# A selective scan whose products VectorE takes straight from PSUM, without GpSimd, without filler matmuls, and with a new order of turns

## The chip, the cores and the metric

One Trainium2 chip, all 8 cores. Each core works on 2 of the 16 batch rows and no core talks to another. The metric is the device time of the slowest core in microseconds (us).

## The reference, cut to what matters

Two decoder layers on `x` (16, 256, 128) with a context of 1601 rows. Six sublayers run one after another; each is followed by a residual add and a layer norm:

```python
x = layernorm(x + L0_attn(x))        # stage A: windowed + latent attention
x = layernorm(x + L0_xattn(x, ctx))  # stage B: slot attention with a GRU, 3 rounds
x = layernorm(x + L0_ffn(x))         # stage C: 16-head attention, value/output mixed from 8 experts
x = layernorm(x + L1_attn(x))        # stage D: selective scan
x = layernorm(x + L1_xattn(ctx, x))  # stage E: 8-head attention over 1857 rows
x = layernorm(x + L1_ffn(x))         # stage F: one expert of 8 per row
```

The part that the change rewrites is stage D. With 256 inner channels and 16 states per channel it is

```python
h = selu(x @ W_in + b_in); delta = softplus(h @ W_delta + b_delta)
Bm = h @ W_B + b_B; Cm = h @ W_C + b_C; A = -exp(A_log)
s[t] = exp(delta[t] * A) * s[t-1] + delta[t] * Bm[t] * h[t]     # per channel and state
y[t] = sum over the 16 states of s[t] * Cm[t]
out = (y + h * D_param) @ W_out + b_out
```

All arithmetic is float32, except that `Bm` and `Cm` are spread over the partitions by bf16 matmuls of a three-way split.

## The kernel before, in words

The two batch rows of a core are two independent sequences, called p (first) and q (second) here. `sequence(seq)` makes, for each of them and for each engine, a generator that issues one small group of instructions per step (`yield`) and waits by hand-placed semaphores. `weave` interleaves the generators of an engine in an order that is written out as a string in `TURNS`: "p2 q1" means two steps of p, then one of q. Each engine has its own string, and within an engine all instructions run strictly in that order, so an instruction that waits holds up everything behind it, of the other sequence too. A letter `h` or `k` is the late context work of p or q, `s` is weight set-up, and `w` is a filler matmul: `warm_tensor` (line 1378) issues 490 single 128x128 matmuls of the identity into an unused piece of PSUM, of 2 passes each; their result is never read.

Each sequence owns four PSUM banks. In stage C, `c_pool` has GpSimd multiply 8 tiles of 128x2048 for the values (line 1580) and 6 for the outputs (line 1596) per sequence; VectorE sums them (lines 1424, 1446) and makes the other 2 output products itself (line 1460). A value product needs that the sum two before it is done; the first output product needs head 7, and product 5 needs head 15. Between them run the 16 heads: scores (TensorE, line 1345), maxima (VectorE, 1487), exponentials (ScalarE, 1544), transposes (TensorE, 1356), copy (ScalarE, 1552), product with the values (TensorE, 1364), scaling (ScalarE, 1557).

Stage D works in 4 chunks (c) of 4 states, with 2 halves of the channels (j). For every pair of states k, TensorE spreads two rows of `Bm` over all partitions (line 1629, into bank 1), ScalarE copies them to SBUF (`d_rows`, line 1780), and GpSimd multiplies four of them by `delta*h` into the state buffer `s[j]` (`d_pool`, line 1826). ScalarE makes the decays `dA[j]` by 4 exponentials (line 1809). VectorE runs the recurrence over 128x1024 in place (line 1745), then multiplies the states by the spread rows of `Cm`, read from PSUM bank 0 (`d_read`, line 1769); these rows come by line 1661. TensorE adds the products of four states into bank 2 (`d_sums`, line 1683, 4 passes of 512 columns). A new product by GpSimd into `s[j]` waits for the last read of that buffer.

In the order of before, q leads p through stages B and C and p leads q from stage D on.

Of the kernel before, what the change touches and what calls it, by code (L numbers as in the profile page):

```python
# [20 lines left out]
KEEP_WARM = (490, 0)  # L21
# [20 lines left out]
    "vector":  # L42
# [13 lines left out]
    "scalar":  # L56
# [8 lines left out]
    "pool":  # L65
        "p2 q2 h1 k1 p1 q1 p1 q1 p1 q1 p1 q1 p1 q1 p2 q2 h2 k2 q6 p6 q3 p2 q2 p4 q1 p3 q3 p2 q2 p2 q2 p2 q2 p2 q2",
# [44 lines left out]
def build(nc, w, out, known):  # L111
# [4 lines left out]
    with ctx:  # L116
# [365 lines left out]
        def sequence(seq):  # L482
# [1117 lines left out]
            class StageD:  # L1600
                def __init__(self):
                    c = Carve()
                    self.h = c(DJ, S)
                    self.dt = c(DJ, S)
                    self.dh = c(DJ, S)
                    self.dA = [c(NC_, S) for _ in range(2)]
                    self.B = [c(NC_, S) for _ in range(2)]
                    self.s = [c(NC_, S) for _ in range(DJ)]
                    early = Carve(c.at)
                    self.yc = c(DJ, NC_, S)  # L1610
                    self.lo = early(DJ, S)
                    self.hi = early(DJ, S)
                    self.a = early(DJ, S)
                    self.bc = early(S)
                    self.part = early(S)
                    self.y = self.lo
# [3 lines left out]
            def d_rows_tensor(pe, c):  # L1620

                for h in range(NC_ // 2):
                    k = NC_ // 2 * c + h
                    yield
                    if k == 0:
                        pe.wait_ge(*at("setup.sel3"))
                    pe.wait_ge(*at("D.bc3" if k == 0 else f"D.B{k - 1}"))
                    for n in range(2):
                        m = pe.matmul(pc[:, 1, S * n:S * n + S], d_sel[:, 2 * k + n, :], d_bc3[:, :], start=True, stop=True)
                    m.then_inc(*done("tensor", f"D.b_p{k}"))  # L1630

            def d_tensor(pe):
# [22 lines left out]
                yield from d_rows_tensor(pe, 0)  # L1655
                for c in range(DS // NC_):
                    for r in range(2):
# [5 lines left out]
                        if r == 0 and c + 1 < DS // NC_:  # L1663
                            yield from d_rows_tensor(pe, c + 1)
# [21 lines left out]
            def d_vector(v):  # L1686
# [51 lines left out]
                for b in range(2):  # L1738
                    mark(v, "vector", v.memset(z.dA[b][:, :, 0:1], 0.0), f"D.start{b}")
                for c in range(DS // NC_):  # L1740
                    for j in range(DJ):
                        yield
                        v.wait_ge(*at(f"D.dbu{c}{j}"))
                        v.wait_ge(*at(f"D.dA{c}{j}"))
                        mark(v, "vector", v.tensor_tensor_scan(z.s[j].rearrange("p n t -> p (n t)"), z.dA[j].rearrange("p n t -> p (n t)"),  # L1745
                                                               z.s[j].rearrange("p n t -> p (n t)"), 0.0, ALU.mult, ALU.add), f"D.s{c}{j}")
                        yield
                        d_read(v, c, 0, j)
                    for j in range(DJ):
                        yield  # L1750
                        d_read(v, c, 1, j)
# [9 lines left out]

            def d_read(v, c, r, j):
# [6 lines left out]
                mark(v, "vector", v.tensor_tensor(z.yc[:, j, 2 * r:2 * r + 2, :], z.s[j][:, 2 * r:2 * r + 2, :], pc[:, 0, :].rearrange("p (n t) -> p n t", t=S), ALU.mult),  # L1769
                     f"D.yc{c}{r}{j}")  # L1770

            def d_rows(a, c):

                for h in range(NC_ // 2):
                    k = NC_ // 2 * c + h
                    yield
                    a.wait_ge(*at(f"D.b_p{k}"))
                    if c >= 2:
                        a.wait_ge(*at(f"D.dbu{c - 2}1"))
                    mark(a, "scalar", a.activation(SD.B[c % 2][:, 2 * h:2 * h + 2, :].rearrange("p n t -> p (n t)"), pc[:, 1, :], ACT.Copy), f"D.B{k}")  # L1780
# [699 lines left out]
```

## Time and profile before

| what | value |
|---|---|
| median of 3 runs | 856.49 us |
| the profiled execution's own time | 857.41 us |
| span of its slowest core (core 5) | 855.3 us |
| spans of all cores | 847.0 to 855.3 us |
| busy share of the span | TensorE 88%, VectorE 65%, ScalarE 45%, GpSimd 24% |
| mean granted TensorE clock, core 5 | 0.930 |

The stages of core 5 lie about at 0 to 121 us (A), 121 to 286 (B, of the later sequence), 241 to 430 (C), 430 to 541 (D), 541 to 817 (E) and 817 to 855 (F). Busy times include overlapping passes, so a busy TensorE is not a TensorE at its peak. The granted clock is 1.0 at 2.4 GHz and 0.5 at 1.2 GHz; a mean between them says how much of the stretch was spent at either.

### The profile page before, as it was taken

The numbers are of one execution on the slowest core, as the hardware profiler recorded it, in microseconds if no ns is written. First come the engines' busy times: TensorE is split into PE (matmuls) and PEld (weight loads), VectorE is DVE, ScalarE is ACT, GpSimd is POOL, SyncE is SP. The second block draws the span as 40 slices with busy tenths as digits, with TensorE's granted clock in tenths as the row PEclk, the third lists the DMA queues.
The fourth block names the chain that finished last, engine by engine and source line by source line (L and its number), as shares of the span: only waits on it lengthen the run. The fifth ranks groups of instructions, "written<-read, shape, count | busy, mean of one in ns | idle before, by whom it ended". The sixth has DMA issues, their size and how long they took to land.

```text
span 855.3 us, 13252 instructions; the slowest of 8 cores (847.0 to 855.3 us)
## 1 busy us (share of the span) xinstructions
PE 749.9 (88%) x5124; PEld 560.4 (66%) x5124; DVE 559.8 (65%) x1212; ACT 381.1 (45%) x903; POOL 208.3 (24%) x94
## 2 busy tenths in 40 slices
PE   4779899999896889997778888899999999999855
PEld 3546688889786678887767554455665665666632
DVE  5686568566588776779987678864545445444386
ACT  1214446566662547761126241255445446447500
POOL 2113232000019298999107442000000000000000
PEclk9787759999999899999899999999999999999975
DMA  5730000000000000000000000000000000000000
GB/s 135 188 99 1 2 1 1 2 1 1 2 1 1 1 2 1 2 1 1 1 2 1 1 1 0 0 2 1 2 1 1 2 1 1 2 1 2 1 2 10
DMA packets 20921, 10.09 MB, mean 12 GB/s; under 512 B 5806, under 2 KB 20604, under 8 KB 20860
## 3 DMA queue, kind: packets, MB, share of 16 engines
q1 hardware_dynamic: 20860, 9.26, 4.3%
q8 instruction: 40, 0.66, 0.3%
q14 instruction: 21, 0.17, 0.1%
HBM read 9.00 MB, written 0.26 MB: 11 GB/s over the span
## 4 chain that ended last, share of the span: by engine, by line
PE 61%; DVE 19%; ACT 7%; issue 7%; POOL 5%; SPq 1%; DMA 0%; DVEq 0%; ACTq 0%; POOLq 0%
PE ps L1981 7%; PE ps L1967 7%; PE ps L1952 7%; PE ps L995 4%; PE ps L986 4%; PE ps L1915 3%; PE ps L1899 3%; PE ps L631 3%; POOL area L1596 3%; PE ps L714 2%; PE ps L1683 2%; PE ps L1364 2%; DVE area L1460 2%; PE ps L1384 2%; DVE area L1745 2%
## 5 line engine op out<-in xcount | busy, mean ns | idle before, releaser
L1384 PE MATMUL ps<-ident 128*128 128x128 f32 x980 | 124.6, 279 | 0.0
L2081 DVE CUSTOM_DVE_ANT_0 area<-ps,area 128x512 f32<-128x512 f32 (+1 forms) x128 | 81.7, 684 | 61.2 <-PE ps L1952 61.1
L1384 PEld LDWEIGHTS ps<-ident 128*128 128x128 f32 x980 | 118.9, 195 | 4.1 <-issue 2.6
L2183 ACT ACTIVATE area<-ps 128x512 f32<-128x512 f32 (+1 forms) x128 | 71.8, 570 | 102.2 <-PE ps L1967 102.0
L1580 POOL TENSOR_TENSOR area<-area 128x2048 f32<-128x2048 f32 x16 | 71.8, 4516 | 135.3 <-DVE area L1478 131.8
L1967 PEld LDWEIGHTS ps<-ident,area 128*128 128x128 f32 x480 | 52.5, 141 | 45.9 <-issue 23.9
L1967 PE MATMUL ps<-ident,area 128*128 128x128 f32 x480 | 75.8, 283 | 3.1 <-ACT area L2174 1.7
L1981 PE MATMUL ps<-area 128*64 128x128 f32 (+1 forms) x960 | 78.3, 284 | 0.1
L1952 PE MATMUL ps<-area 64*128 64x512 f32 (+1 forms) x256 | 64.5, 593 | 1.9 <-DVE area L2081 1.3
L1981 PEld LDWEIGHTS ps<-area 128*64 128x64 f32 (+1 forms) x960 | 50.1, 135 | 23.6 <-issue 16.7
L1826 POOL TENSOR_TENSOR area<-area 128x1024 f32<-128x1024 f32 x16 | 41.5, 2622 | 76.5 <-DVE area L1734 42.8
L1596 POOL TENSOR_TENSOR area<-area 128x2048 f32<-128x2048 f32 x12 | 57.7, 4846 | 6.6 <-issue 4.0
L2174 ACT ACTIVATE area<-area 128x1857 f32<-128x1857 f32 x32 | 58.8, 1839 | 0.2
L1745 DVE TENSOR_TENSOR_SCAN area<-area 128x1024 f32<-128x1024 f32 x16 | 43.2, 2715 | 12.2 <-ACT area L1809 9.7
L1240 ACT ACTIVATE area<-ps,area 128x256 f32<-128x256 f32 (+1 forms) x78 | 36.4, 474 | 28.0 <-DVE area L1186 27.9
L1544 ACT ACTIVATE c_prob<-ps,area 128x256 f32<-128x256 f32 x64 | 30.1, 482 | 30.2 <-DVE area L1487 30.0
L986 PE MATMUL ps<-area 128*128 128x256 f32 (+1 forms) x156 | 40.6, 384 | 2.5 <-DVE area L1195 1.5
L995 PEld LDWEIGHTS ps<-area 128*128 128x128 f32 (+1 forms) x312 | 40.3, 191 | 3.1 <-DVE area L1178 0.6
L1364 PE MATMUL ps<-area 128*128 128x64 f32 x256 | 34.0, 277 | 9.3 <-ACT area L1552 9.2
L995 PE MATMUL ps<-area 128*128 128x129 f32 (+1 forms) x312 | 41.5, 275 | 0.1
L932 POOL TENSOR_TENSOR area<-area 96x1024 f32<-96x1024 f32 (+1 forms) x12 | 21.0, 1750 | 83.8 <-DVE area L742 83.8
L1926 DVE COPY area<-ps 128x512 f32<-128x512 f32 (+2 forms) x30 | 16.2, 556 | 38.0 <-PE ps L1915 38.0
(350 smaller groups left out, 1399.3 us busy)
## 6 DMA issues: line engine op xcount, KB each, us to landing
area<-in_ctx SPq DMA_DIRECT2D x4, 768.0 KB
kvT<-in_L_ffn_Wq SPq DMA_DIRECT2D x1, 512.0 KB, 4.3
kvT<-in_L_ffn_Wk SPq DMA_DIRECT2D x1, 512.0 KB, 5.6
e_wkv<-in_L_xattn_w_kv SPq DMA_DIRECT2D x1, 512.0 KB, 4.1
f_we<-in_L_ffn_We SPq DMA_DIRECT2D x1, 512.0 KB
e_mask<-in_mask_BxS_bf SPq DMA_DIRECT2D x2, 200.1 KB, 5.8
X<-in_x SPq DMA_DIRECT2D x2, 128.0 KB, 3.5
kvT<-in_L_ffn_Wv SPq DMA_DIRECT2D x1, 256.0 KB, 5.6
```

The lines of the kernel that those rows point to most:

```text
L986: o = pe.matmul(B_SCORES[g % 2][0:rows(m), S * (m % 2):S * (m % 2) + S], z.pT[:, P * m:P * m + rows(m)], z.qk, start=True, stop=True)
L995: o = pe.matmul(pa[:, 1, S * j:S * j + P + 1], z.att[0:rows(m), m % B_RING, P * j:P * j + P], z.pw[0:rows(m), m % B_RING, :], start=m == 0 ...
L1384: pe.matmul(ph[:, S:S + P], ident[:, :], ident[:, :], start=True, stop=True)
L1580: mark(g, "pool", g.tensor_tensor(z.e[n % 2].rearrange("p (h d e) -> p h d e", h=4, e=CE), over(z.mix[:, i, 4 * j:4 * j + 4, :].unsqueeze( ...
L1596: mark(g, "pool", g.tensor_tensor(to, weights, heads, ALU.mult), f"C.prodo{n}")
L1745: mark(v, "vector", v.tensor_tensor_scan(z.s[j].rearrange("p n t -> p (n t)"), z.dA[j].rearrange("p n t -> p (n t)"), z.s[j].rearrange("p ...
L1952: m = pe.matmul(pf[:, r, 0:hi - lo], SE.qT[64 * r:64 * r + 64, p, P * i:P * i + P], SE.kT[64 * r:64 * r + 64, lo:hi], start=True, stop=True)
L1967: m = pe.transpose(ph[0:erows(t), P * (2 * (t % 2) + r):P * (2 * (t % 2) + r) + P], SE.s[n % 2][:, r, P * t:P * t + erows(t)], ident[:, :])
L1981: m = pe.matmul(pf[64 * r:64 * r + 64, 2, P * i:P * i + P], SE.v[0:erows(t), t, 64 * r:64 * r + 64], SE.pT[g % E_RING][0:erows(t), t % 2, ...
L2081: mark(v, "vector", v.tensor_tensor_reduce(out=z.s[n % 2][:, r, lo:hi], in0=pf[:, r, 0:hi - lo], in1=z.neg[:, lo:hi], scale=1.0, scalar=z. ...
L2174: mark(a, "scalar", a.activation(z.s[n % 2][:, r, :], z.s[n % 2][:, r, :], ACT.Exp, bias=z.nmx[:, n, r:r + 1], accum_out=z.rs[:, n, r:r + ...
L2183: mark(a, "scalar", a.activation(z.pT[g % E_RING][0:q, 0:len(t), :, :].rearrange("p t r q -> p (t r q)"), ph[0:q, 0:2 * P * len(t)], ACT.C ...
```

## The change

1. `KEEP_WARM` goes from 490 to 0: no filler matmul is left.
2. Stage D: `d_rows` (ScalarE copies) and `d_pool` (GpSimd products) are gone. VectorE multiplies `delta*h` by the spread `Bm` rows straight from PSUM, two states at a time (`d_driven`). There are two sets of state buffers, used in turn by even and odd chunks, so the products of the next chunk can be made while this one is read. TensorE spreads the rows of `Bm` pair by pair instead of two pairs at a time.
3. All strings of `TURNS` are new. They are too long to show. Read step by step they say: p now leads through the last round of stage B and enters stage C first, when TensorE has done that round for both sequences; q's own end of stage B stands among p's first steps of stage C (before, 12 us of stage C stood inside the other's stage B on TensorE, and the later end of B came after four heads of the earlier C). GpSimd's value products start with p's six, then q's six. In stage D p starts, q then overtakes it, and q leads from there to the end.

```diff
-KEEP_WARM = (490, 0)
+KEEP_WARM = (0, 0)
...
-                    self.B = [c(NC_, S) for _ in range(2)]
-                    self.s = [c(NC_, S) for _ in range(DJ)]
+                    self.s = [[c(NC_, S) for _ in range(DJ)] for _ in range(2)]
...
+            def d_rows_tensor(pe, k):
+                yield
+                if k == 0:
+                    pe.wait_ge(*at("setup.sel3"))
+                pe.wait_ge(*at("D.bc3" if k == 0 else f"D.dbu{k - 1}1"))
...
-                        if r == 0 and c + 1 < DS // NC_:
-                            yield from d_rows_tensor(pe, c + 1)
+                        if c + 1 < DS // NC_:
+                            yield from d_rows_tensor(pe, 2 * c + 2 + r)
...
+                for k in range(NC_ // 2):
+                    yield
+                    d_driven(v, k)
                 for c in range(DS // NC_):
+                    more = c + 1 < DS // NC_
+                    yield
+                    d_scan(v, c, 0)
+                    if more:
+                        yield
+                        d_driven(v, 2 * c + 2)
+                    yield
+                    d_scan(v, c, 1)
+                    yield
+                    d_read(v, c, 0, 0)
+                    yield
+                    d_read(v, c, 0, 1)
+                    if more:
+                        yield
+                        d_driven(v, 2 * c + 3)
+                    yield
+                    d_read(v, c, 1, 0)
+                    yield
+                    d_read(v, c, 1, 1)
...
+            def d_driven(v, k):
+                z = SD
+                c, h = divmod(k, NC_ // 2)
+                v.wait_ge(*at(f"D.b_p{k}"))
+                for j in range(DJ):
+                    mark(v, "vector", v.tensor_tensor(z.s[c % 2][j][:, 2 * h:2 * h + 2, :], over(z.dh[:, j:j + 1, :], [P, 2, S]),
+                                                      pc[:, 1, :].rearrange("p (n t) -> p n t", t=S), ALU.mult), f"D.dbu{k}{j}")
...
-            def d_rows(a, c):
...
-            def d_pool(g):
...
-                "pool": lambda g: chain(a_pool(g), c_pool(g), d_pool(g)),
+                "pool": lambda g: chain(a_pool(g), c_pool(g)),
```

## Rows read from the trace of the kernel before

**Rows 1.** The page: the chain that ended last, by engine.
```profile
PE 61%; DVE 19%; ACT 7%; issue 7%; POOL 5%; SPq 1%; DMA 0%; DVEq 0%; ACTq 0%; POOLq 0%
```

**Rows 2.** Busy time by stretch (length; PE, PEld, DVE, ACT, POOL; granted clock; DMA).
```profile
44.00:128.00 84.00, 72.32 (x405) 54.50 (x404) 55.31 (x142) 30.87 (x63) 23.99 (x12) 0.70 0.08 22
132.00:250.00 118.00, 113.46 (x730) 100.78 (x729) 80.15 (x214) 74.79 (x236) 5.04 (x2) 1.00 0.00 1
...
299.00:409.00 110.00, 96.59 (x796) 87.08 (x796) 85.89 (x85) 57.30 (x200) 101.91 (x22) 0.98 0.00 1
409.00:447.00 38.00, 31.16 (x220) 27.66 (x220) 33.09 (x70) 6.89 (x14) 0.00 (x0) 0.96 0.00 1
447.00:536.00 89.00, 74.64 (x406) 52.18 (x406) 68.26 (x67) 35.48 (x81) 41.50 (x16) 0.92 0.00 1
536.00:548.00 12.00, 10.38 (x38) 5.28 (x37) 10.69 (x44) 3.04 (x10) 0.00 (x0) 1.00 0.00 0
548.00:800.00 252.00, 247.93 (x1966) 156.30 (x1964) 122.12 (x358) 132.51 (x205) 0.00 (x0) 1.00 0.01 1
```

**Rows 3.** The same stretches, instructions of line 1384 alone (the filler matmuls).
```profile
132.00:250.00 118.00, 15.46 (x116) 15.04 (x116) 1.00 0.00 1
...
299.00:409.00 110.00, 43.27 (x336) 39.97 (x336) 0.98 0.00 1
409.00:447.00 38.00, 17.08 (x130) 16.32 (x130) 0.96 0.00 1
447.00:536.00 89.00, 33.54 (x271) 32.80 (x270) 0.92 0.00 1
```

**Rows 4.** Timeline of GpSimd in stage C (start, length; idle before and releaser).
```profile
253.71 22.52 POOL L1580 TENSOR_TENSOR area<-area 128x2048 f32<-128x2048 f32 x5 [116.60 <-DVE area L1478]
...
298.62 13.41 POOL L1580 TENSOR_TENSOR area<-area 128x2048 f32<-128x2048 f32 x3 [15.22 <-DVE area L1478]
...
386.60 21.91 POOL L1596 TENSOR_TENSOR area<-area 128x2048 f32<-128x2048 f32 x4 [1.86 <-ACT area L1557]
```

**Rows 5.** Timeline of VectorE while GpSimd works: line 1150, then lines 1745 and 1769.
```profile
272.43 4.09 DVE L1150 TENSOR_TENSOR area<-area 128x256 f32<-128x256 f32 x1
...
467.43 4.27 DVE L1745 TENSOR_TENSOR_SCAN area<-area 128x1024 f32<-128x1024 f32 x1 [2.36 <-ACT area L1809]
...
474.40 1.25 DVE L1769 TENSOR_TENSOR area<-area,ps 128x512 f32<-128x512 f32 x2
...
515.49 4.46 DVE L1745 TENSOR_TENSOR_SCAN area<-area 128x1024 f32<-128x1024 f32 x2
```

**Rows 6.** Stage D's operations, one line each (ns min/median/max, first and last start).
```profile
L1745 DVE TENSOR_TENSOR_SCAN area<-area x16: 2259/2284/4437, 451.1 to 530.6; 128x1024 f32<-128x1024 f32 x16
L1769 DVE TENSOR_TENSOR area<-area,ps x32: 653/679/690, 455.0 to 535.0; 128x512 f32<-128x512 f32 x32
L1826 POOL TENSOR_TENSOR area<-area x16: 2340/2354/4357, 447.2 to 524.2; 128x1024 f32<-128x1024 f32 x16
L1683 PE MATMUL ps<-area,ident x64: 591/593/1220, 460.0 to 537.1; 128*128 128x512 f32 x64
```

**Rows 7.** Timeline of TensorE: stage A (clock low, then high), then the sums of D.
```profile
66.84 2.73 PE L714 MATMUL ps<-area 96*96 96x9 f32 x16 [0.90 <-ACT area L874]
...
74.69 1.45 PE L714 MATMUL ps<-area 96*96 96x9 f32 x16
...
481.72 3.60 PE L1683 MATMUL ps<-area,ident 128*128 128x512 f32 x8
```

**Rows 8.** Timeline of VectorE: p's delta*h, and stage E's first maximum.
```profile
446.37 0.69 DVE L1734 TENSOR_TENSOR area<-area 128x512 f32<-128x512 f32 x1
...
548.33 0.68 DVE L2081 CUSTOM_DVE_ANT_0 area<-ps,area 128x512 f32<-128x512 f32 x1
```

**Rows 9.** Who waited for whom, 447 to 536 us (us in total, times, longest).
```profile
DVE area L1769 <- PE ps L1661: 8.0, 5, 2.3
```

**Rows 10.** The page, costliest groups: the recurrence (busy, mean ns; idle before, releaser).
```profile
L1745 DVE TENSOR_TENSOR_SCAN area<-area 128x1024 f32<-128x1024 f32 x16 | 43.2, 2715 | 12.2 <-ACT area L1809 9.7
```

More of the change, by code:

```diff
@@ L28 @@
         "p2 q2 h1 k1 p1 q1 p1 q2 p2 q1 p1 q1 p1 q1 s2 p1 s2 q1 p1 q1 p1 s1 p1 q1 s2 p1 q1 p2 q1 s1 q2 s4 p2 q1 p1 q2 p3 "
[13 rows of a table removed]
[12 rows of a table added]
     "vector":
         "p2 q2 p2 q1 p1 q1 p1 q2 p1 q2 p2 q1 p2 q2 p2 q1 p1 q1 p1 q1 s1 q1 s4 p2 q1 p1 q1 s1 p1 q1 p2 q1 p1 s1 q2 p1 s1 "
[12 rows of a table removed]
-    "scalar":
[8 rows of a table removed]
[13 rows of a table added]
+    "scalar":
[9 rows of a table added]
     "pool":
-        "p2 q2 h1 k1 p1 q1 p1 q1 p1 q1 p1 q1 p1 q1 p2 q2 h2 k2 q6 p6 q3 p2 q2 p4 q1 p3 q3 p2 q2 p2 q2 p2 q2 p2 q2",
+        "p2 q2 h1 k1 p1 q1 p1 q1 p1 q1 p1 q1 p1 q1 p2 q2 h2 k2 p6 q6 p2 q2 p2 q1 p1 q1 p1 q2 p2 q2",
 }
@@ L1618, in sequence @@
             SD = StageD()
[L1620 to L1630, printed above, removed]
+            def d_rows_tensor(pe, k):
[3 more added lines that the diff above has]
+                pe.wait_ge(*at("D.bc3" if k == 0 else f"D.dbu{k - 1}1"))
+                for n in range(2):
+                    m = pe.matmul(pc[:, 1, S * n:S * n + S], d_sel[:, 2 * k + n, :], d_bc3[:, :], start=True, stop=True)
+                m.then_inc(*done("tensor", f"D.b_p{k}"))
             def d_tensor(pe):
@@ L1655, in d_tensor @@
                 yield from d_rows_tensor(pe, 0)
+                yield from d_rows_tensor(pe, 1)
                 for c in range(DS // NC_):
@@ L1739, in d_vector @@
                     mark(v, "vector", v.memset(z.dA[b][:, :, 0:1], 0.0), f"D.start{b}")
+                for k in range(NC_ // 2):
+                    yield
+                    d_driven(v, k)
                 for c in range(DS // NC_):
-                    for j in range(DJ):
+                    more = c + 1 < DS // NC_
+                    yield
+                    d_scan(v, c, 0)
+                    if more:
                         yield
[L1743 to L1746, printed above, removed]
-                        yield
[L1748 to L1751, printed above, removed]
+                        d_driven(v, 2 * c + 2)
[6 more added lines that the diff above has]
+                    if more:
+                        yield
+                        d_driven(v, 2 * c + 3)
[3 more added lines that the diff above has]
+                    d_read(v, c, 1, 1)
                 yield
@@ L1760, in d_vector, with d_scan @@
                 yield from norm_vector_2(v, "D", res, X)
+            def d_driven(v, k):
[5 more added lines that the diff above has]
+                                                      pc[:, 1, :].rearrange("p (n t) -> p n t", t=S), ALU.mult), f"D.dbu{k}{j}")
+            def d_scan(v, c, j):
+                z = SD
+                state = z.s[c % 2][j].rearrange("p n t -> p (n t)")
+                v.wait_ge(*at(f"D.dbu{2 * c + 1}{j}"))
+                v.wait_ge(*at(f"D.dA{c}{j}"))
+                mark(v, "vector", v.tensor_tensor_scan(state, z.dA[j].rearrange("p n t -> p (n t)"), state, 0.0, ALU.mult, ALU.add), f"D.s{c}{j}")
             def d_read(v, c, r, j):
@@ L1768, in d_read @@
                 v.wait_ge(*at(f"D.s{c}{j}"))
-                mark(v, "vector", v.tensor_tensor(z.yc[:, j, 2 * r:2 * r + 2, :], z.s[j][:, 2 * r:2 * r + 2, :], pc[:, 0, :].rearrange("p (n t) -> p n t", t=S), ALU.mult),
+                mark(v, "vector", v.tensor_tensor(z.yc[:, j, 2 * r:2 * r + 2, :], z.s[c % 2][j][:, 2 * r:2 * r + 2, :], pc[:, 0, :].rearrange("p (n t) -> p n t", t=S), ALU.mult),
                      f"D.yc{c}{r}{j}")
-            def d_rows(a, c):
[L1774 to L1780, printed above, removed]
             def d_scalar(a):
@@ L1795, in d_scalar @@
                 yield
-                yield from d_rows(a, 0)
                 for c in range(DS // NC_):
-                    if c + 1 < DS // NC_:
-                        yield from d_rows(a, c + 1)
                     for j in range(DJ):
@@ L1812, in d_scalar @@
                 yield from norm_scalar(a, "D")
-            def d_pool(g):
-                z = SD
-                for c in range(DS // NC_):
-                    for j in range(DJ):
-                        yield
-                        if j == 0:
-                            g.wait_ge(*at(f"D.B{NC_ // 2 * c + NC_ // 2 - 1}"))
-                        if c == 0 and j == 0:
-                            g.wait_ge(*at("D.dh"))
-                        if c >= 1:
-                            g.wait_ge(*at(f"D.yc{c - 1}1{j}"))
-                        mark(g, "pool", g.tensor_tensor(z.s[j], over(z.dh[:, j:j + 1, :], [P, NC_, S]), z.B[c % 2], ALU.mult), f"D.dbu{c}{j}")
             e_mask8 = sb(f"e_mask8{seq}", [P, SC], U8)
```

67 rows, old and new, of the table TURNS are left out of this document.

## The prediction, made before the changed kernel was run

> **What bounds the kernel now.** I read the chain that ended last first [rows 1]: TensorE has 61% of it, VectorE 19%, GpSimd 5%. That is an average over stages with different limits, so next come the busy times by stretch [rows 2] and the filler matmuls' share of them [rows 3].
>
> Stage B (132 to 250) is full on TensorE, 113.5 us of 118, of which 15.5 are filler. Stage C (299 to 409) has GpSimd busy 101.9 us of 110, and TensorE 96.6, of which 43.3 are filler: only 53.3 us are its own work. GpSimd's timeline [rows 4] shows the same as a queue: 28 products of 128x2048 from 253.7 to 408.5, 4.50 us each where they run back to back (22.52 for 5), with one large hole, 15.2 us in which the later sequence's picks were not ready. The end of stage C and the head of D (409 to 447) are VectorE's, 33.1 us busy of 38. Stage D's scan (447 to 536) has VectorE busy 68.3 of 89, TensorE 74.6 with 33.5 filler (41.1 own), GpSimd 41.5. Stage E (548 to 800) is TensorE's alone, 247.9 of 252; the change leaves its work alone.
>
> A second fact decides how to cost D [rows 5, 6]. A recurrence takes 2.26 us alone but up to 4.44; the one at 467.43 took 4.27. GpSimd's product has a minimum of 2.34 and a maximum of 4.36. So GpSimd and VectorE take turns there: the later waits for the earlier to end. The small product of line 1150 in stage C took 4.09 us, where half the elements of line 1769's 0.68 us would take about 0.4. The reads of line 1769, whose second operand lies in PSUM, stay between 653 and 690 ns whether GpSimd works or not. Mean over minimum, the 16 recurrences carry (2.72 - 2.26) x 16 = 7.3 us of such waiting [rows 10].
>
> **Stage D, worked as VectorE's own ledger.** Before, from p's `delta*h` at 446.4 to the first maximum of stage E at 548.3, are 101.9 us [rows 8]. After, I add what VectorE must do from that `delta*h` to the last read of the later sequence:
>
> - 32 products from PSUM. No such line exists yet; the nearest is line 1769, same shape, same kinds of operands, 0.679 us alone. Back to back two take 1.25, so each costs 0.57 to 0.68 of the engine; I take 0.61: 19.5 us (bounds 18.2 and 21.7).
> - 32 reads, unchanged, 19.5 us.
> - 16 recurrences without GpSimd in the way: two take 4.46, so 2.23 each: 35.7 us (36.2 at the minimum latency).
> - What is left of the other sequence's head (split of the rows, bias, absolute value, `delta`, `delta*h`): about 3.7 us, from 68.3 minus 43.2 and 20.5 for recurrences and reads, less p's first norm steps.
> - q, now ahead, goes through its norm, its latent norm, two key copies and the mask before p's last read: of the 10.7 us busy in 536 to 548 [rows 2] about 7.8.
> - Waits. Now they are 12.2 us ahead of the recurrences, 9.7 of them for the decays [rows 10], and 8.0 for spread rows of `Cm` [rows 9]. ScalarE loses 16 copies, and the decays of a chunk can start when the recurrence before is over; each spread row now has a step of the other sequence between it and its use, in the order as written. But the rows come from a TensorE that may run at half clock. I take 5 (bounds 2 and 14).
>
> Sum 91.2. After the last read TensorE still has the last sums, q's latent transpose, keys and queries and p's output product ahead of the first scores. 8 passes of 512 columns take 3.6 us at full clock [rows 7], so a call of sums (4) takes 1.7, the scores as much in columns 1.1 or more, and each of the five smaller steps between, with its copy, 0.9 to 1.5: about 9 to 11 us. Before it was 12.7 (from 535.65, the end of the last read [rows 6], to 548.3). With 10: 101.2, against 101.9. So stage D gives back 0.7 us, and not the 40 us of GpSimd that vanish: those lay beside VectorE, not ahead of it. Two key chunks that p had behind it at this point are still to do in the stage that TensorE bounds: +2.
>
> **Stage C.** The queue of GpSimd is the term. In the old order 44.9 us lie between the first product of the leader and the first of the follower after its picks (253.7 to 298.6). In the new one the follower's stage B ends while the leader makes its first products. Its picks are mostly products of two SBUF tiles, which wait for GpSimd [rows 5], but GpSimd itself waits for VectorE's sums in the same queue, so they get through by about six GpSimd products plus some 8 picks of 0.7 and the leader's steps between: about 41.5 us. Gain 3.4. The remaining 22 products are 99 us at 4.50 and took 109.9 (298.6 to 408.5); I keep those 11 us of gaps. Bounds: no gain, or gaps gone too, -14.
>
> **The filler matmuls.** In B they stand in a full TensorE, yet the new order takes out of B the work of C that stood inside it; I set B at 0 (bounds -4 and +2). In C, D's head and D they buy the clock. The row to go by is stage A, which has no filler: granted clock 0.70 on average [rows 2], and its 16 passes of line 714 take 2.73 us when low and 1.45 when high [rows 7]; a pass of line 1683 goes from 0.59 to 1.22 [rows 6]. At 0.70 the own 53.3 us of C become 76, still under 110, but heads get longer and the last four products of GpSimd wait for heads 15: +3 (bounds -5, the filler ahead of real work gone, and +13). D's head has 14.1 us of own TensorE work in 38, partly in series: +2 (bounds 0 and +6). The Trainium skill's "TensorE: Matmul & The Clock Gate", Part 1, says that the throttled state is the default and activity releases it; by that rule the whole of C and D would run low, which is the second case below. Stage A's 0.70 bears it out in part.
>
> Sum: -0.7 + 2 - 3.4 + 0 + 3 + 2 = +2.9, less 1.5 that I give to operands no longer queued behind a filler in the end of C (17.1 us of filler in 409 to 447 [rows 3]): +1.4. The profiled execution took 857.4 (its span of 855.3 and 2.1 around it), so 858.8; the median of the runs is 0.9 below it: 858.
>
> **The other cases.** (a) *Slower: the clock stays low.* In C 53.3 us of own work are 107 at 0.5, of 110: TensorE takes GpSimd's place as the bound, and heads 15 come 13 us late. D's sums go from 1.7 to 3.4 us each, 16 times, 55 us of own work beside VectorE's 90, with the chain after the last read 4 us longer; D's head +4. Together 858 + 10 + 3 + 2 + 4 = about 877. It decides if the mean granted clock in 299 to 409 falls under some 0.6. For it: stage A; against it: own work of B keeps 1.00 with few fillers. Chance 0.22.
> (b) *Faster: GpSimd's queue in C closes up.* With the gaps of 11 us gone and stage D's waits at 2: 858 - 11 - 3 - 3 (no loss of clock) = about 841. For it: GpSimd really is the fullest engine there; against: the gaps are waits for heads, which a slower TensorE makes longer. Chance 0.18.
> (c) *The change of D does not do what it says*: VectorE's ledger is 91 us and any extra wait adds to it directly; if each spread row arrives late by 0.5 us, 28 times, stage D alone is +14: about 872. Chance 0.08.
> The forecast itself, 850 to 868, has 0.52.
>
> Range 842 to 878. Faster by over 2% (about what a measurement of this kernel can tell from no change; under 839) 0.12, slower by over 2% (above 873.6) 0.22, within 0.66.
>
> **What would show it.** VectorE's new product line at 0.65 to 0.70 us, x32; no recurrence above 2.3 us; GpSimd's last instruction in stage C about 3 us nearer to its first; stage D's busy VectorE above 85% where it is 77%; the granted clock of C and D between 0.65 and 0.85. Wrong would be a clock that stays at 1.0 without fillers, a GpSimd queue with holes over 15 us, or a first maximum of E more than 106 us after the leader's `delta*h`.

## The result, and the profile after

The changed kernel takes 843.5 us (median of 4 runs, 842.5 to 845.0) where the kernel before takes 856.2. The ratio is 0.986, with a 95% interval of 0.983 to 0.988. So it is 13 us faster: inside the 2% that I had called no change, but clearly on the other side of the 858 us that I had forecast. Some executions of a kernel ran several per cent longer, with the cores of a die at a lower granted clock; every time given here is the median of the others.

The page of the changed kernel; its slowest core is core 0:

```profile
span 842.2 us, 11277 instructions; the slowest of 8 cores (835.6 to 842.2 us)
...
PE 674.9 (80%) x4144; PEld 477.6 (57%) x4144; DVE 577.1 (69%) x1244; ACT 369.3 (44%) x887; POOL 167.3 (20%) x78
...
PE 57%; DVE 25%; ACT 8%; issue 6%; POOL 2%; SPq 1%; DMA 0%; DVEq 0%; ACTq 0%
```

Against [rows 1], GpSimd nearly left the chain (2% where it had 5%), and VectorE has 25% where it had 19%. The busy times by stretch (columns as in [rows 2]):

```profile
132.00:250.00 118.00, 106.69 (x617) 90.34 (x616) 75.95 (x220) 74.55 (x238) 0.00 (x0) 0.97 0.00 1
253.00:293.00 40.00, 20.74 (x98) 15.29 (x94) 39.32 (x31) 14.25 (x35) 27.45 (x7) 0.76 0.00 0
293.00:415.00 122.00, 92.89 (x466) 74.77 (x465) 84.59 (x83) 58.60 (x202) 102.39 (x22) 0.63 0.00 1
415.00:450.00 35.00, 17.72 (x61) 12.56 (x62) 30.45 (x53) 3.87 (x9) 0.00 (x0) 0.58 0.00 0
450.00:525.00 75.00, 44.81 (x130) 20.88 (x129) 72.69 (x97) 27.90 (x64) 0.00 (x0) 0.77 0.00 1
...
540.00:790.00 250.00, 245.43 (x1976) 162.25 (x1975) 129.63 (x386) 131.71 (x209) 0.00 (x0) 1.00 0.01 1
```

Without fillers the granted clock fell to 0.63 in stage C and to 0.58 in the head of D, where [rows 2] has 0.98 and 0.96. In D's scan VectorE is busy 72.7 us of 75. The queue of GpSimd in stage C (timeline), to be held against [rows 4]:

```profile
253.03 13.31 POOL L1581 TENSOR_TENSOR area<-area 128x2048 f32<-128x2048 f32 x3 [121.43 <-DVE area L1479]
...
292.73 35.62 POOL L1581 TENSOR_TENSOR area<-area 128x2048 f32<-128x2048 f32 x8 [7.33 <-DVE area L1479]
342.82 8.97 POOL L1581 TENSOR_TENSOR area<-area 128x2048 f32<-128x2048 f32 x2 [14.47 <-DVE area L1500]
...
392.15 22.34 POOL L1597 TENSOR_TENSOR area<-area 128x2048 f32<-128x2048 f32 x4 [2.49 <-ACT area L1558]
```

The follower's products start 39.7 us after the leader's (292.73 - 253.03; 44.9 before, 41.5 forecast). But a hole of 14.5 us opened behind them at 328, and the last product ends at 414.5, 6 us later than before: the gain of the order was lost again. Part of that hole is the order's own: with the clock mostly back (run 5 below) 7.2 us of it remain. Stage D and its start into E on VectorE (lines of the scan with their totals, then single rows of the timeline):

```profile
L1787 DVE TENSOR_TENSOR_SCAN area<-area 128x1024 f32<-128x1024 f32 x16 | 36.3, 2278 | 0.0
L1796 DVE TENSOR_TENSOR area<-area,ps 128x512 f32<-128x512 f32 x32 | 20.4, 673 | 0.0
L1778 DVE TENSOR_TENSOR area<-area,ps 128x512 f32<-128x512 f32 x32 | 20.3, 677 | 2.1 <-PE ps L1627 2.0
```

```profile
456.13 0.67 DVE L1733 TENSOR_TENSOR area<-area 128x512 f32<-128x512 f32 x1
...
537.37 1.28 DVE L1908 COPY area<-ps 128x512 f32<-128x512 f32 x2
...
539.31 0.68 DVE L1796 TENSOR_TENSOR area<-area,ps 128x512 f32<-128x512 f32 x1
...
540.88 0.93 DVE L2106 TENSOR_SCALAR area<-e_mask 128x1601 f32<-128x1601 uint8 x1
...
544.73 0.69 DVE L2110 TENSOR_SCALAR area<-ps 128x512 f32<-128x512 f32 x1 [1.20 <-PE ps L2014]
...
549.20 0.66 DVE L2081 CUSTOM_DVE_ANT_0 area<-ps,area 128x512 f32<-128x512 f32 x1
```

The recurrences dropped from a mean of 2715 ns [rows 10] to 2278 and wait for nothing; the new product takes 677 ns. The leader's `delta*h` comes 9.8 us later than in [rows 8] and stage E's first maximum 0.9 us later. So on the slowest core nothing was gained up to stage E. The gain is behind it. (Line 1908 is q's two key copies, 1796 at 539.31 the last read, 2106 the mask, 2110 the scaling of the queries.)

To see where, I cut every core's trace at the same seven events and took the median over the 8 cores. The events are GpSimd's first and last product of C, the leader's `delta*h`, the last read of D, the first and the last scores pass of E, and the end. The columns with numbers are the runs told of below, in their order.

| us | before | after | 1 | 2 | 3 | 4 | 5 | 6 | 7 |
|---|---|---|---|---|---|---|---|---|---|
| up to the first product | 253.1 | 254.7 | 254.5 | 249.8 | 254.8 | 251.0 | 254.9 | 255.0 | 254.9 |
| GpSimd's 28 products | 154.8 | 160.3 | 168.7 | 154.9 | 160.3 | 154.8 | 154.5 | 165.2 | 160.3 |
| to `delta*h` | 37.9 | 34.7 | 42.5 | 37.9 | 35.0 | 38.8 | 49.0 | 46.8 | 35.0 |
| to D's last read | 89.4 | 83.0 | 89.7 | 90.2 | 83.0 | 84.0 | 84.0 | 83.3 | 83.0 |
| to the first scores pass | 11.3 | 9.2 | 12.8 | 13.3 | 11.1 | 8.1 | 9.5 | 9.1 | 9.2 |
| first to last scores pass | 242.2 | 233.7 | 242.2 | 233.6 | 246.5 | 233.7 | 233.6 | 233.6 | 255.1 |
| to the end | 62.8 | 61.2 | 64.4 | 60.6 | 66.3 | 60.6 | 61.2 | 61.2 | 60.4 |

The first scores to the last take 242.2 us on each core before and 233.7 on each core after, at a granted clock of 1.00 in both. The passes are the same, but for 4 more in after: two key chunks that before were done ahead of the first scores.

### The profile page after: what moved, and what is told of

Same layout as the page of the kernel before. It is cut to its first block, busy times and chain, and to the rows that moved or that the text cites. A ratio compares the mean times of both kernels' runs of the same rounds, so it can differ in the third digit from the quotient of the medians.

```text
span 842.2 us, 11277 instructions; the slowest of 8 cores (835.6 to 842.2 us)
## 1 busy us (share of the span) xinstructions
PE 674.9 (80%) x4144; PEld 477.6 (57%) x4144; DVE 577.1 (69%) x1244; ACT 369.3 (44%) x887; POOL 167.3 (20%) x78
## 4 chain that ended last, share of the span: by engine, by line
PE 57%; DVE 25%; ACT 8%; issue 6%; POOL 2%; SPq 1%; DMA 0%; DVEq 0%; ACTq 0%
PE ps L1981 7%; PE ps L1967 7%; PE ps L1952 7%; PE ps L1365 4%; PE ps L1915 4%; PE ps L987 3%; PE ps L1899 3%; PE ps L996 3%; PE ps L632 3%; PE ps L715 2%; DVE area L1425 2%; DVE area L1787 2%; PE ps L1682 2%; DVE area L1461 2%; PE ps L1346 2%
## 5 line engine op out<-in xcount | busy, mean ns | idle before, releaser
L2183 ACT ACTIVATE area<-ps 128x512 f32<-128x512 f32 (+1 forms) x128 | 69.3, 567 | 99.7 <-PE ps L1967 99.5
L1967 PEld LDWEIGHTS ps<-ident,area 128*128 128x128 f32 (+1 forms) x480 | 52.7, 141 | 45.2 <-issue 23.3
L1967 PE MATMUL ps<-ident,area 128*128 128x128 f32 (+1 forms) x480 | 71.7, 281 | 3.8 <-ACT area L2174 2.5
L1981 PE MATMUL ps<-area 128*64 128x128 f32 (+1 forms) x960 | 71.4, 281 | 0.1
L1365 PE MATMUL ps<-area 128*128 128x64 f32 x256 | 49.2, 361 | 14.4 <-ACT area L1553 14.4
L1365 PEld LDWEIGHTS ps<-area 128*128 128x128 f32 x256 | 45.5, 269 | 23.0 <-ACT area L1553 13.5
L1823 ACT ACTIVATE area<-area,d_A 128x255 f32<-128x255 f32 x64 | 26.9, 495 | 43.3 <-DVE area L1787 41.1
L1187 DVE TENSOR_REDUCE area<-ps 128x2 f32<-128x512 f32 (+1 forms) x42 | 27.3, 650 | 25.1 <-PE ps L987 24.9
L1447 DVE TENSOR_REDUCE area<-area 128x256 f32<-128x2048 f32 x16 | 36.2, 2277 | 6.5 <-POOL area L1597 6.5
L1488 DVE TENSOR_REDUCE area<-ps 128x2 f32<-128x512 f32 x32 | 21.5, 678 | 26.0 <-PE ps L1346 25.9
L1425 DVE TENSOR_REDUCE area<-area 128x256 f32<-128x2048 f32 x16 | 36.3, 2277 | 4.2 <-POOL area L1581 4.2
```

Of the source, the lines that this page charges most:

```text
L1365: m = pe.matmul(pc[:, 2, CD * i:CD * i + CD], ct_[h % 2][:, j, P * i:P * i + P], z.v[:, j, h % 8, :], start=j == 0, stop=j == TT - 1)
L1425: mark(v, "vector", v.tensor_reduce(z.v[:, i, 4 * (j % 2):4 * (j % 2) + 4, :], z.e[m % 2].rearrange("p (h d e) -> p h d e", h=4, e=CE), AX ...
L1967: m = pe.transpose(ph[0:erows(t), P * (2 * (t % 2) + r):P * (2 * (t % 2) + r) + P], SE.s[n % 2][:, r, P * t:P * t + erows(t)], ident[:, :])
L1981: m = pe.matmul(pf[64 * r:64 * r + 64, 2, P * i:P * i + P], SE.v[0:erows(t), t, 64 * r:64 * r + 64], SE.pT[g % E_RING][0:erows(t), t % 2, ...
L2183: mark(a, "scalar", a.activation(z.pT[g % E_RING][0:q, 0:len(t), :, :].rearrange("p t r q -> p (t r q)"), ph[0:q, 0:2 * P * len(t)], ACT.C ...
```

## What is different inside stage E

TensorE's timeline of a stretch of 9 us in E, before and after:

```profile
650.83 0.66 PE L1981 MATMUL ps<-area 128*64 128x128 f32 x8
651.41 0.81 PE L1899 MATMUL ps<-kvT,e_wkv 128*128 128x321 f32 x2
652.06 0.82 PE L1967 MATMUL ps<-ident,area 128*65 128x128 f32 x6
652.81 0.66 PE L1981 MATMUL ps<-area 128*64 128x128 f32 x8
...
658.42 0.44 PE L1981 MATMUL ps<-area 65*64 65x128 f32 x4
658.79 0.66 PE L1967 MATMUL ps<-ident,area 128*128 128x128 f32 x4
659.37 0.66 PE L1981 MATMUL ps<-area 128*64 128x128 f32 x8
```

```profile
643.54 1.13 PE L1899 MATMUL ps<-kvT,e_wkv 128*128 128x512 f32 x2
644.51 1.04 PE L1967 MATMUL ps<-ident,area 128*128 128x128 f32 x8
645.38 1.02 PE L1899 MATMUL ps<-kvT,e_wkv 128*128 128x512 f32 x2
...
646.77 1.09 PE L1981 MATMUL ps<-area 128*64 128x128 f32 x16
647.79 1.67 PE L1952 MATMUL ps<-area 64*128 64x321 f32 x8
```

The third field behind the line is what a pass uses of the array. Transposes and projections (lines 1967, 1899, 1915) use all of it, products with the values (1981) half of its columns, scores (1952) half of its rows. Where a pass of p and one of q of the same kind stand side by side, 16 passes of line 1981 take 1.09 us. In two groups of 8 they take 0.66 each: 0.23 us more.

Going through all passes between the first and the last scores, a pass of the full array behind one of its kind starts 109 to 112 ns later. Two passes on the two halves of the columns start 7 ns apart, and the next pair 103 ns later. But from full to half columns, or back, it is 202 to 205 ns, on ready operands. Scores of 512 columns start 7 and about 424 ns apart in turn; but the second pair of a group comes 527 ns behind the first, and a pass of another kind 519 ns behind the last. So a change costs time there too, as the groups of line 1952 in before show: 8 passes side by side take 1.99 us, and two groups of 4 would take 2.26.

```profile
605.61 1.99 PE L1952 MATMUL ps<-area 64*128 64x512 f32 x8
611.77 1.13 PE L1952 MATMUL ps<-area 64*128 64x512 f32 x4
```

Counted so, before has 272 changes of kind, after 199. If these 73 are all that differs, each costs 0.12 us (8.5 / 73). It is not all, as run 8 shows.

## The experiments

My theory after the result: the gain is the order of E and F; up to E the parts of the change cancel. The rivals: the gain comes from the dropped fillers, from stage D, or from C.

**1. Only the fillers dropped, old order, old stage D.**

```diff
-KEEP_WARM = (490, 0)
+KEEP_WARM = (0, 0)
```

> The kernel before with its order of turns and its stage D, only the 490 filler matmuls taken out. Theory (the fillers hold the clock through C and D, and up to the start of E their loss cancels what the new order and the new D win): the granted clock of 299 to 409 us falls from 0.98 to about 0.65, GpSimd's last product ends some 10 us later than 408.5, D's head takes 3 to 4 us more, and the old D's spread rows come later: 870 to 876 us. The time from the first to the last scores pass of E stays 242. Rival (the fillers only stand in the way of real work, and dropping them is the gain of 13 us): 843 to 850 us.

879.8 us, ratio 1.030 (1.026 to 1.034). Windows of its slowest core, the first and second with a clock of 0.75 and 0.55:

```profile
293.00:415.00 122.00, 89.79 (x504) 70.55 (x502) 84.35 (x97) 64.71 (x213) 91.78 (x20) 0.75 0.00 1
415.00:450.00 35.00, 12.57 (x52) 10.67 (x53) 26.07 (x37) 3.18 (x8) 10.29 (x3) 0.55 0.00 0
```

The fillers bought more than either side said (at most 876). GpSimd's products stretch by 13.9 us, the head of D by 4.6, and E's passes by nothing. The loss is about 24 us; most of it is made before `delta*h` (466.4 us where it was 445.7). "Fillers are in the way" falls for the old order.

**2. Old A to D with fillers, new order of E and F** (p and q exchanged there, since p leads).

```diff
 TURNS = {
-    # E and F: the old strings of the four engines
+    # E and F: the new strings, p for q and q for p
```

> The kernel before as it was up to the last step of stage D (fillers, GpSimd products, order of turns), then the new order of turns for stages E and F, with p and q exchanged because p leads into E there. Theory (the gain lies in the order of E and F: fewer changes between full-array and half-array passes, and a closer end): first to last scores pass about 234 us where it was 242, the end after the last scores 5 us shorter, together 843 to 846 us. Rival (the gain comes from fillers, stage D or stage C, and E only happens to be shorter with them): 855 to 858 us, with the scores passes of E over 242 us.

845.1 us, ratio 0.9875 (0.984 to 0.991): nearly the whole gain of the change with neither its stage D, nor its stage C, nor its missing fillers. Its last scores pass and its second copy of E's output:

```profile
782.40 0.81 PE L1954 MATMUL ps<-area 64*128 64x321 f32 x4
```

```profile
807.91 0.42 DVE L2141 COPY res<-ps 128x256 f32<-128x256 f32 x1 [1.81 <-PE ps L2067]
```

From the first to the last scores it has 233.6 us, as after. From the last scores to the copy are 25.5 us where before has 28.5 (788.83 and 817.30).

**3. The reverse: new A to D without fillers, old order of E and F.**

```diff
 TURNS = {
-    # E and F: the new strings of the four engines
+    # E and F: the old strings, p for q and q for p
```

> The changed kernel up to the last step of stage D (no fillers, VectorE's products, new order of turns), then the old order of turns of stages E and F, with p and q exchanged. Theory (up to the start of E the parts of the change cancel; the gain is the order of E and F): first to last scores pass 242 us, 854 to 858 us. Rival (the gain is made before E): 842 to 846 us.

864.9 us, ratio 1.012 (1.008 to 1.016). The rival falls: without the new order of E the change is a loss. But the theory's number (at most 858) is missed by 7 us too. From first to last scores it took 246.5 us, not 242.2, though there are 272 changes again. The other 4.3 us are nearly all waits that the splice itself brought in (the steps between TensorE's passes that are longer than the longest regular one of their width, which is 213 ns at 128 columns and 534 at 512, add up to 6.7 us beyond it, where before has 2.8), and the end is 3.5 us longer than before's. So this run overstates what the order is worth, and run 2 is the better measure of it.

**4. Old order and fillers up to C, new D, new order of D to F.** 325 fillers are left.

```diff
-KEEP_WARM = (0, 0)
+KEEP_WARM = (325, 0)
 TURNS = {
-    # A to C: new
+    # A to C: the old strings, with their fillers
```

> Stages A to C as in the kernel before with their order and their fillers (325 of the 490; those that stood in D are gone), and the new stage D and the new order of D, E and F. Theory (dropping the fillers cost about 10 us net in C, the new D gave 8 to 9 us, the order of E and F 13 us): GpSimd's last product ends at 408 to 410 us again, the leader's delta*h is made at 446 to 449, E's first maximum at 536 to 541, total 832 to 838 us. Rival (what C loses D's waits hide, or the new D needs the new C ahead of it): 842 to 846 us.

834.9 us, ratio 0.976 (0.973 to 0.978): faster than both kernels, and the theory's number. Stage C's stretch, its last products, and E's first maximum:

```profile
293.00:415.00 122.00, 108.31 (x857) 97.62 (x858) 97.21 (x98) 62.87 (x212) 102.39 (x22) 0.97 0.00 1
```

```profile
387.08 21.91 POOL L1598 TENSOR_TENSOR area<-area 128x2048 f32<-128x2048 f32 x4 [1.85 <-ACT area L1559]
...
541.10 0.66 DVE L2082 CUSTOM_DVE_ANT_0 area<-ps,area 128x512 f32<-128x512 f32 x1
```

The clock is back at 0.97 and the products at 154.8 us. Against run 2, which has the same A to C and the same order of E, only D differs: 84.0 us to the last read where the old D has 90.2, and 8.1 from there to the scores where it has 13.3. The new stage D is worth 10 to 11 us (the medians of the totals differ by 10.2), with no filler in it at a granted clock of 0.77.

**5. The changed kernel with 409 fillers in C and D's head,** ahead of TensorE steps that had waited.

```diff
-KEEP_WARM = (0, 0)
+KEEP_WARM = (409, 0)
 TURNS = {
-    # C, head of D: no w
+    # w ahead of each step that had waited 0.3 us or more: wait x 0.8 / 0.133 of them
```

> The changed kernel with 409 filler matmuls put back, only in stage C and in the head of D, ahead of the TensorE steps that waited 0.3 us or more in the trace of after; everything else as changed. Theory (without fillers stage C and D's head lose 12 to 20 us to the clock, and the new order hides that loss instead of making fillers needless): granted clock of 293 to 415 us up from 0.63 to about 0.9, GpSimd's 28 products in 146 to 152 us where they took 160, total 826 to 834 us. Rival (the new order no longer needs the clock, GpSimd paces C): products in 160 us, total 842 to 846 us.

849.7 us, ratio 0.992 (0.990 to 0.994): 6 us slower than the change. Neither side had this. Half of the theory holds: the clock of 293 to 415 is 0.90, and the products take 154.5 us where the change has 160.3 (146 to 152 were expected). But the head of D takes 49.0 us instead of 34.7. The timeline of TensorE, then VectorE's at the same time:

```profile
409.54 24.73 PE L1387 MATMUL ps<-ident 128*128 128x128 f32 x220
434.10 1.04 PE L1373 MATMUL ps<-ident,area 128*128 128x128 f32 x8
435.39 2.05 PE L1378 MATMUL ps<-c_woT,area 128*128 128x128 f32 x16 [0.25 <-ACT area L1565]
```

```profile
428.06 2.29 DVE L1449 TENSOR_REDUCE area<-area 128x256 f32<-128x2048 f32 x1
436.58 0.42 DVE L555 TENSOR_TENSOR res<-ps,X 128x256 f32<-128x256 f32 x1 [6.24 <-PE ps L1378]
```

A block of 24.7 us of fillers was still running while VectorE, done with its sum at 430.3, stood idle 6.2 us for the real matmul behind it. A filler is harmless only while what it stands ahead of is not ready. A wait measured at the low clock, in a stage that then got faster, is no measure of how many fit. That these blocks are all of the 14 us was not tried by a run without them.

**6. The same with 124 more, 4 ahead of each of 31 of the heads' value products.**

```diff
-KEEP_WARM = (409, 0)
+KEEP_WARM = (533, 0)
 TURNS = {
+    # w4 ahead of each product of a head with its values
```

> As the run before it, with 4 more fillers ahead of each of 31 value products of the heads (533 in all). Theory: the clock in C at 0.95 or more and 824 to 832 us, as the fillers fit in TensorE's idle time. Rival: each filler ahead of a ready step delays a head by 0.13 us, and the 124 of them add 3 to 8 us to the run before it.

858.4 us, ratio 1.002 (1.001 to 1.003). The rival holds, and its price of 3 to 8 us was near: 8.6 us more, at a clock of 0.99 in C, with the products at 165.2 us, 10.7 more than in run 5. Here the clock had little left to give and each filler only delays a head that GpSimd waits for.

**7. More changes of kind in E.** In the changed kernel's E, on TensorE alone, 76 pairs of neighbouring steps of p and q are exchanged, so that there are 304 changes; no instruction is added.

```diff
 TURNS = {
     "tensor":
-        # E: ... q.pT p.pT p.o q.o ...
+        # E: ... q.pT p.o p.pT q.o ...
```

> The changed kernel; on TensorE in stage E alone, neighbouring steps of p and q are exchanged, each by one place at most, so that passes of the full array, of a half of its columns and of a half of its rows alternate more often: 304 changes of kind between the first and the last scores where the changed order has 199 and the order of before 272. No instruction is added. Theory (a change of kind costs about 0.1 us): 105 changes more, first to last scores pass from 233.7 to about 243 to 246 us, total 853 to 856 us. Rival (the order of steps matters only through waits for other engines, and neighbours may be exchanged freely): 234 to 236 us, total 843 to 846 us.

865.5 us, ratio 1.011 (1.009 to 1.013): 22 us slower, first to last scores 255.1 us. The rival, that neighbours may be exchanged freely, falls. The effect is larger than the theory's: 21.4 us for 105 changes, 0.20 each. A part of it is waiting that the exchange brought (the overlong steps add up to 8.4 us where after has 3.5); the rest is 0.16 us for each change. The control, as many pairs exchanged with the number of changes left at 199, was not run. So this run's time alone does not separate the change of kind from the departure from the planned order; the next run does, outside the kernel's own work.

**8. The disputed cost by itself,** 1,260 matmuls of the identity (the text below says 1,500; its groups add up to 1,260) appended to run 4 on TensorE; the diff shows the groups of 8, ahead of them stand the long runs and behind them 60 groups of 2.

```diff
+            for n in range(15):
+                for m in range(8):
+                    pe.matmul(pt[:, 0:P], ident[:, :], ident[:, :], start=True, stop=True)
+                for m in range(8):
+                    pe.matmul(pt[64 * (m % 2):64 * (m % 2) + 64, P:P + P], ident[:, 0:64], ident[:, :], start=True, stop=True)
...
```

> The disputed cost by itself: the kernel of the fourth run with 1,500 matmuls of the identity appended on TensorE after all its work, on operands that are ready, into a bank that nobody reads: 540 on the full array, 240 on alternating halves of the columns, then 120 and 120 in groups of 8, then 120 and 120 in groups of 2. Theory (the change of kind costs, not a wait): at full clock the passes of a group of 8 keep the pitch of the long runs, about 109 ns for a full pass, and every change of kind takes about 200 ns; the groups of 2, with 119 changes where those of 8 have 29, take some 90 x 0.1 = 9 us longer for the same 240 matmuls. Rival (a change costs nothing when the operands are ready): both blocks take the same time within 1 us.

TensorE's timeline on core 0 (each matmul is two passes):

```profile
887.88 53.76 PE L2403 MATMUL ps<-ident 128*128 128x128 f32 x480
941.57 26.42 PE L2405 MATMUL ps<-ident 128*64 128x128 f32 x480
967.92 2.05 PE L2408 MATMUL ps<-ident 128*128 128x128 f32 x16
...
1013.01 0.71 PE L2413 MATMUL ps<-ident 128*128 128x128 f32 x4
1013.65 0.44 PE L2415 MATMUL ps<-ident 128*64 128x128 f32 x4
1014.02 0.71 PE L2413 MATMUL ps<-ident 128*128 128x128 f32 x4
...
1073.29 0.44 PE L2415 MATMUL ps<-ident 128*64 128x128 f32 x4
```

The long runs give 53.7 us for 480 full passes and 26.4 for 480 half ones, so 240 of each should take 40.0. In groups of 8 they took 45.1 (967.92 to 1013.01) with 30 changes, in groups of 2 some 60.6 (to 1073.6) with 120. That is 0.17 us for a change in both blocks. Operands were always ready and the clock was 1.00, so it is no wait for another engine. The rival falls; the theory's direction holds, and its 9 us for 90 changes were 15.5. It took only the pitch at the border (205 and 202 ns). The passes behind it are slow too: the second full pass comes after 213 ns, the second pair of halves after 153.

By this price the 73 changes would be 12.6 us, and stage E gave 8.5. To see what stands against it, I split the stretch from the first to the last scores pass on core 0 into what its passes take at their steady pitch, what is added to that up to the longest regular step (213, 320, 375 and 534 ns at 128, 256, 321 and 512 columns), and what is beyond. The steady pitch is 110, 216, 271 and 431 ns for full passes of these widths, 7 and 103 in turn for halves of the columns, and 7 and 424 (321 columns: 262) for scores.

| us | before | after | run 3 | run 7 |
|---|---|---|---|---|
| passes at their steady pitch | 194.1 | 195.8 | 194.1 | 195.8 |
| added at the changes of kind | 45.3 | 34.3 | 45.7 | 51.0 |
| waits beyond the longest step | 2.8 | 3.5 | 6.7 | 8.4 |
| changes of kind | 272 | 199 | 272 | 304 |
| added per change | 0.167 | 0.172 | 0.168 | 0.168 |

So 0.17 us for a change holds inside the kernel too, in all four orders (a small wait next to a change counts with it). The new order of E saves 11.0 us of changes. It gives back 1.7 for the two key chunks (4 passes at 431 ns) and 0.7 in waits, which leaves the 8.5. Run 7 pays 16.7 us for its 105 changes and 4.9 for waits.

The Trainium skill's "TensorEngine Tiling (Array Packing)", section Tiling Modes, states that changing the tiling mode drains TensorE, and that tiles work independently of each other. By that rule the trace agrees twice: 0.17 us for a change of mode, and 7 ns between two passes on the two halves of the columns.

## Why the prediction was wrong

**The step that failed: "the change leaves its work alone".** I set E and F at nothing because no instruction of theirs changed, and took [rows 2]'s TensorE, busy 247.9 of 252, as a floor. The work was the same; the order was not, and item 3 of the change said so. A busy TensorE held 272 changes of kind. Run 2 shows the size: 11 us by its ratio (856 x 0.0125), of which 8.6 lie between the first and the last scores. The new order ends E closer too: from the last scores to the second copy of its output are 25.5 us for 28.5 (781.21 to 806.71 in the changed kernel). What the new order saves in changes of kind is 11.0 us, a term that the sum put at nothing. The one term that I did give to stage E, +2 for two more key chunks, was right: 1.7 us, hidden in the net gain.

**Up to E the sum was near by luck.** I had the first maximum at -0.6 us against before (the terms -0.7, -3.4, +3, +2 and -1.5); the slowest core shows +0.9 and the median of the cores -3.1. Term by term:

- *The fillers, +3, +2 and less 1.5.* Too small by far: 20.7 us up to `delta*h` in the old order (run 1). I priced heads as if they lay beside GpSimd's queue. They are in series with it: a product waits for a head, and a head's next step for a sum (run 6, whose extra fillers delay heads alone, has the products 10.7 us longer than run 5). The second case had it right that the clock decides, and its 10 us for stage C were 13.9 in the old order. What I should have read was [rows 3] with the question what the 43 us of filler hold up.
- *The order of C, -3.4.* The 41.5 us between the leader's and the follower's first product became 39.7. Yet its worth depends on the clock: without fillers it is 15.2 us up to `delta*h` (466.4 in run 1, 451.2 after), with the clock held the products take 154.5 us (run 5) and 154.8 before, so nothing. The two terms can't be summed as if independent, as I did. Net +5.5 us at the median, +9.8 on the slowest core, where I had +0.1.
- *Stage D, -0.7.* The mechanism was right (VectorE is the ledger, no recurrence is stretched), and the size was off: 83.9 us to the last read where I had 91.2, and 9.2 from there where I had 10. Two items of the sum were too large: 5 us of waits (VectorE idles 2.3 us in 450 to 525; the wait for spread rows of `Bm` is 2.0), and 7.8 us of q's first steps of E ahead of the last read. Only about 4 of them came there, the key copies among them (537.37). The rest came behind it (the latent norm's end and the mask, 540.88), next to waits that VectorE has there anyway. Run 4 against run 2 gives the whole at 10 us.
- *Stage B, 0.* The first product came at 254.7 us for 253.1.

**The cases.** The slower case (877) had the low clock, and the clock of 299 to 409 fell to 0.64, just above the 0.6 that I had set for it; run 1, without the new orders and the new stage D, took 879.8. The faster case (841) has the time nearly right and the mechanism wrong: the 11 us of gaps behind the follower's first product did not close but grew to 23 (121.8 us for 22 products), with the new hole of 14.5. The range of 842 to 878 held the time, at its edge.

## What to carry to other kernels

A new order of the same instructions is a change to the stage that TensorE bounds. Count there how often neighbouring passes change the part of the array that they use, at 0.17 us each, and put the passes of two independent sequences that are of one kind side by side. Fillers that hold the clock and an order that shortens waits are no sum: price each with the other as it will be, and put a filler only where what is behind it is surely not ready. Where a large change brings little, run its parts: the stage with the loss was worth undoing (834.9 us against 843.5).

## What the runs showed of the hardware that I had not expected

- A change between passes on the full array and on half of its columns costs 0.17 us, on ready operands at full clock: 205 and 153 ns for the first two steps into the halves (7 and 103 within), 202 and 213 ns out of them (112 within). Scores on half of the rows pay too: 527 ns to the second pair of a group and 519 out of it, against 424 within.
- The granted clock hardly touches a stage that VectorE bounds: D's scan took 83.0 us at 0.77 and VectorE was busy 97% of it. But in stage C, where TensorE was busy only 53 us of 110 with its own work, the loss of the clock came with 13.9 us more for GpSimd's products in the old order (0.98 to 0.75), and the head of D with 4.6 more (0.55).
